# Two-layer transformer block: inverse softmax sums in fp32r parts, a maxima bank for the last scores, the last span inverted from PSUM, rows of ones by GpSimd

### What is the reference?

```python
def attention(h, W_qkv, b_qkv, W_proj, b_proj):       # 16 heads, D = 18
    q, k, v = split((h @ W_qkv + b_qkv).reshape(B, N, 3, 16, 18))
    attn = softmax(einsum('bqhd,bkhd->bhqk', q, k) * 18 ** -0.5)
    return einsum('bhqk,bkhd->bqhd', attn, v).reshape(B, N, 288) @ W_proj + b_proj

x = x + gate_msa * attention(modulate(layernorm(x)))
x = x + gate_mlp * mlp(modulate(layernorm(x)))        # layer 1: experts weighted by a top-2 gate
```

### What does the change do?

- The inverse of the sums is split by VectorE into a rounded fp32r part and the rest (a copy and a subtraction behind the reciprocal). The parts go by two DMAs to rows 18 and 19 of each 32, and the spread is one fp32r matmul with a selection matrix that picks both rows. The fp32 spread before it runs as two matmul instructions in the trace.
- In the steps that have no maxima left (the last 11 of 128), the fourth score block goes into a bank of the maxima ring, so each step has four banks for scores, and the heads are taken in order 0, 1, 2, 3.
- The last span isn't inverted over the two DMAs: TensorE spreads the sums themselves by the fp32 selection matrix, VectorE takes the reciprocal of 128 x 512 from PSUM, then multiplies.
- GpSimd fills the K tiles with ones (whole tiles, 128 x 2048) ahead of the loads of keys into them; the tile of ones and its DMAs are gone. TensorE has no wait on ones any more.
- The loads of the first group are issued by GpSimd's queue instead of the SP queue; the loads of group 2 wait until the first row of maxima has landed.
- The selection matrix of two rows is built by GpSimd in the first stage.

```diff
--- before.py
+++ after.py
@@ -127,6 +127,7 @@
         sc = sb("sc", [CK, NK, B], F32)
         ones = sb("ones", [B, P], F32)
         pick = sb("pick_entry", [B, B, P], F32)
+        both = sb("both_rows", [P, P], F32)
         w = [sb(f"w_ada{l}", [CK, NK, 6 * C], F32) for l in range(2)]
         brow = [sb(f"b_ada_rows{l}", [B, 6 * C], F32) for l in range(2)]
         arow = [sb(f"ada_rows{l}", [B, 6 * C], F32) for l in range(2)]
@@ -184,6 +185,14 @@
             nc.gpsimd.affine_select(out=v, in_=v, compare_op=ALU.not_equal, fill=1.0, base=-D,
                                     pattern=[[-32, HG], [0, 32]], channel_multiplier=1).then_inc(sel_ready, 1)
             pool.wait_ge(sel_ready, 1)
+            nc.gpsimd.tensor_copy(both[:], T.sel[:]).then_inc(sel_ready, 1)
+            pool.wait_ge(sel_ready, 2)
+            v = both[:].rearrange("p (j d) -> p j d", j=HG)
+            nc.gpsimd.affine_select(out=v, in_=v, compare_op=ALU.not_equal, fill=1.0, base=-D - 1,
+                                    pattern=[[-32, HG], [0, 32]], channel_multiplier=1).then_inc(sel_ready, 1)
+            pool.wait_ge(sel_ready, 3)
+            nc.gpsimd.tensor_copy(T.sel_parts[:], both[:]).then_inc(sel_ready, 1)
+            pool.wait_ge(sel_ready, 4)
 
         @block.scalar
         def _(act):
@@ -419,12 +428,6 @@
             eng.dma_start(K[rows, :, :].bitcast(F32), heads[1, k, i]).then_inc(sem, 16)
 
 
-def load_ones(sp, T, K, sem):
-
-    for i in range(2):
-        sp.dma_start(K[i * LANES + ROWS:i * LANES + ROWS + 2, :, :].bitcast(F32), T.ones_rows[:]).then_inc(sem, 16)
-
-
 QK_BANKS = 3
 
 
@@ -477,14 +480,6 @@
                             dst = T.qk_scr[b * GPB + hg, qk, :, off:off + r, ds(half * BLK, BLK)]
                             sp.dma_start(dst.rearrange("t r n -> r t n"), parts[c][r0:r0 + r, :, :].bitcast(F32)
                                          ).then_inc(stored[c], 16)
-                if b == 0:
-
-                    for c in range(QK_CHUNKS):
-                        sp.wait_ge(stored[c], 16 * pieces[c] * (HALVES + 1))
-                    sp.wait_ge(v_filled, 4)
-                    load_ones(sp, T, T.KS0, group_in)
-                    load_group(sp, T, 0, T.QS0, T.KS0, group_in)
-            sp.wait_ge(group_in, LOADS + 32)
             for c in range(QK_CHUNKS):
                 sp.wait_ge(stored[c], 16 * pieces[c] * (NBLK + 1))
 
@@ -494,9 +489,13 @@
             v = T.V[:].rearrange("p g k (j d) -> p (g k j) d", j=HG)
             nc.gpsimd.memset(v[:, :, D:D + 1], 1.0).then_inc(v_filled, 1)
             nc.gpsimd.memset(v[:, :, D + 1:32], 0.0).then_inc(v_filled, 1)
-            nc.gpsimd.memset(T.ones_rows[:], 1.0).then_inc(v_filled, 1)
+            nc.gpsimd.memset(T.KS0[:].bitcast(F32), 1.0).then_inc(v_filled, 1)
             nc.gpsimd.memset(T.wp[:, 0, :, :], 0.0).then_inc(v_filled, 1)
             pool.wait_ge(v_filled, 4)
+            for c in range(QK_CHUNKS):
+                pool.wait_ge(stored[c], 16 * pieces[c] * (HALVES + 1))
+            load_group(pool, T, 0, T.QS0, T.KS0, group_in)
+            pool.wait_ge(group_in, LOADS)
 
         @block.scalar
         def _(act):
@@ -599,7 +598,6 @@
 UNITS = HG * TPB
 PER_STEP = UNITS // KT
 AHEAD = 6
-HEAD_ORDER = (0, 2, 1, 3)
 TURN_LEAD, COPY_LAG, RECIP_LAG, SPREAD_LAG = 3, 1, 3, 6
 
 
@@ -614,6 +612,14 @@
 
     first = UNITS + AHEAD + PER_STEP * st
     return range(first, min(first + PER_STEP, SPANS * UNITS))
+
+
+TAIL = next(st for st in range(STEPS) if not units_of(st))
+
+
+def head_order(st):
+
+    return (0, 2, 1, 3) if st < TAIL else (0, 1, 2, 3)
 
 
 def span_turned(st):
@@ -667,13 +673,15 @@
         mrow = sb("neg_max_rows", [UNITS, 2, P], F32R)
         OZ = [sb(f"OZ{s}", [P, BLK], F32) for s in range(HALVES)]
         sums = [sb(f"sums{s}", [P, HG * BLK // P], F32) for s in range(HALVES)]
-        inv = [sb(f"inverse{s}", [P, HG * BLK // P], F32) for s in range(HALVES)]
-        RR = [sb(f"inverse_rows{s}", [P, BLK], F32) for s in range(HALVES)]
+        full = sb("inverse", [P, HG * BLK // P], F32)
+        inv = [sb(f"inverse_parts{s}", [P, 2, HG * BLK // P], F32R) for s in range(HALVES)]
+        RR = [sb(f"inverse_rows{s}", [P, BLK], F32R) for s in range(HALVES)]
+        last = sb("last_inverse", [P, BLK], F32)
         psS = banks("scores", 3)
         psM = banks("for_max", 2, 2)
         psO = banks("out", 1)[0]
 
-        ones_in = sem("ones_in")
+        ones_set = sem("ones_set")
         loaded = [sem(f"loaded{s}") for s in range(SLOTS)]
         m_loaded = [sem(f"m_loaded{half}") for half in range(HALVES)]
         scores_ready = sem("scores_ready")
@@ -687,10 +695,18 @@
         sums_in = [sem(f"sums_in{s}") for s in range(HALVES)]
         inv_ready = [sem(f"inv_ready{s}") for s in range(HALVES)]
         inv_in = [sem(f"inv_in{s}") for s in range(HALVES)]
+        inverted = sem("inverted")
+        last_inverse = sem("last_inverted")
         wp_in = sem("wp_in")
         wp_gated = sem("wp_gated")
 
         maxima, turned, divided = ring_counts()
+
+        def score_bank(st, n):
+
+            if st < TAIL or n < 3:
+                return psS[(HG * min(st, TAIL) + n) % 3][:]
+            return psM[st % 2][:, 1, :]
 
         block = ctx.enter_context(nc.Block())
 
@@ -716,10 +732,10 @@
                 if g == 0:
                     sp.wait_ge(rows_zero, HALVES)
                 sp.wait_ge(inv_ready[half], g + 1)
-                sp.dma_start(RR[half][rows, :], inv[half][:]).then_inc(inv_in[half], 16)
-
-            for s in range(1, SLOTS):
-                load_ones(sp, T, KS[s], ones_in)
+                for e in range(2):
+                    sp.dma_start(RR[half][slice(D + e, P, 32), :].bitcast(F32), inv[half][:, e, :].bitcast(F32)
+                                 ).then_inc(inv_in[half], 16)
+
             store_max(0)
             for j in range(HG):
                 for g in range(GPB):
@@ -732,17 +748,21 @@
                     turn_sums(span - 1)
                 if span + 1 < SPANS:
                     store_max(span + 1)
-            turn_sums(SPANS - 1)
             for half in range(HALVES):
-                sp.wait_ge(inv_in[half], 16 * GROUPS)
+                sp.wait_ge(inv_in[half], 32 * (GROUPS - half))
             sp.wait_ge(wp_in, 16 * (H + 1))
 
         @block.gpsimd
         def _(pool):
+            for s in range(1, SLOTS):
+                nc.gpsimd.memset(KS[s][:].bitcast(F32), 1.0).then_inc(ones_set, 1)
             for half in range(HALVES):
-                nc.gpsimd.memset(RR[half][:], 0.0).then_inc(rows_zero, 1)
+                nc.gpsimd.memset(RR[half][:].bitcast(F32), 0.0).then_inc(rows_zero, 1)
+            pool.wait_ge(ones_set, SLOTS - 1)
 
             for g in range(1, GROUPS):
+                if g == SLOTS - 1:
+                    pool.wait_ge(m_loaded[0], 64)
                 if g >= SLOTS:
                     pool.wait_ge(scores_ready, (g - SLOTS + 1) * HALVES * KT * HG)
                 load_group(pool, T, g, QS[g % SLOTS], KS[g % SLOTS], loaded[g % SLOTS])
@@ -765,9 +785,9 @@
             for st in range(STEPS):
                 if st >= 2:
                     act.wait_ge(pv_done, st - 1)
-                for n, j in enumerate(HEAD_ORDER):
+                for n, j in enumerate(head_order(st)):
                     act.wait_ge(scores_ready, HG * st + n + 1)
-                    nc.scalar.activation(PR[st % 2][:, j, :], psS[(HG * st + n) % 3][:], ACT.Exp, scale=SCALE
+                    nc.scalar.activation(PR[st % 2][:, j, :], score_bank(st, n), ACT.Exp, scale=SCALE
                                          ).then_inc(exp_done, 1)
                     if n == 0 and (span := span_behind(st, COPY_LAG)) is not None:
                         finish(span)
@@ -801,7 +821,12 @@
             def recip(span):
                 g, half = divmod(span, HALVES)
                 dve.wait_ge(sums_in[half], 16 * g + 16)
-                nc.vector.reciprocal(inv[half][:], sums[half][:]).then_inc(inv_ready[half], 1)
+                nc.vector.reciprocal(full[:], sums[half][:]).then_inc(inverted, 1)
+                dve.wait_ge(inverted, 2 * span + 1)
+                nc.vector.tensor_copy(inv[half][:, 0, :], full[:]).then_inc(inverted, 1)
+                dve.wait_ge(inverted, 2 * span + 2)
+                nc.vector.tensor_tensor(inv[half][:, 1, :], full[:], inv[half][:, 0, :].bitcast(F32), ALU.subtract
+                                        ).then_inc(inv_ready[half], 1)
 
             def divide(span):
                 nonlocal ring
@@ -810,6 +835,14 @@
                 nc.vector.tensor_tensor(T.O[:, g, half * BLK:(half + 1) * BLK], OZ[half][:], psM[ring % 2][:, 0, :],
                                         ALU.mult).then_inc(ring_read, 1)
                 ring += 1
+
+            def last_divide(span):
+                g, half = divmod(span, HALVES)
+                dve.wait_ge(ring_ready, ring + 1)
```

(35 more changed lines are left out.)

### What does the profiler show before the change?

The page is one execution under the profiler, slowest core; times in us unless marked ns, Lnnn a source line. Parts: engine busy times, 40 slices in busy tenths (PEclk is TensorE's granted clock), DMA queues, the critical chain, the costliest instruction groups (busy, mean ns, idle before and its releaser), DMA issues. The chain is left out here.

```text
span 1785.3 us, 25087 instructions
## 1 busy us (share of the span) xinstructions
PE 1582.0 (89%) x9016; PEld 999.5 (56%) x9016; DVE 1167.6 (65%) x1617; ACT 818.2 (46%) x1478; POOL 284.2 (16%) x337
## 2 busy tenths in 40 slices
PE   4858999999978898858999999987689999899998
PEld 1643333333326797643333333325479889789997
DVE  3628888888816354628888888805475665755554
ACT  0522777777764322532777777752422122222221
POOL 1014222220004000114222220004040220500000
PEclk9876999999999899986999999968799999999999
DMA  6365222220002000355222220002020010100000
GB/s 171 109 167 69 42 42 42 42 41 3 2 3 69 29 0 0 110 168 68 42 42 42 42 43 2 2 1 71 22 72 0 23 47 0 46 0 0 8 19 26
DMA packets 61129, 77.20 MB, mean 43 GB/s; under 512 B 29066, under 2 KB 41420, under 8 KB 61024
## 3 DMA queue, kind: packets, MB, share of 16 engines
q1 hardware_dynamic: 46264, 51.32, 10.2%
q0 software_dynamic: 14784, 24.82, 9.1%
HBM read 53.59 MB, written 21.23 MB: 42 GB/s over the span
## 5 line engine op out<-in xcount | busy, mean ns | idle before, releaser
L785 DVE TENSOR_REDUCE att_neg_max<-att_for_max 128x1 f32<-128x1024 f32 x512 | 603.3, 1220 | 97.5 <-PE att_for_max L848 95.5
L770 ACT ACTIVATE att_probs<-att_scores 128x512 f32<-128x512 f32 x1024 | 532.9, 604 | 263.0 <-PE att_scores L881 262.9
L892 PE MATMUL att_out<-att_probs,V 128*32 128x512 f32 x2048 | 282.1, 624 | 0.0
L881 PE MATMUL att_scores<-att_QS,att_KS 56*128 56x512 f32 x640 | 237.7, 462 | 32.6 <-ACT att_probs L770 32.6
L848 PE MATMUL att_for_max<-att_KS,att_QS 54*128 54x512 f32 x640 | 243.7, 464 | 0.0
L881 PEld LDWEIGHTS att_scores<-att_QS,att_KS 56*128 56x128 f32 x640 | 105.3, 189 | 218.5 <-ACT att_probs L770 169.8
L1297 DVE CAST mlp_hidden_parts<-heads_out 128x512 fp32r<-128x512 f32 x180 | 87.7, 487 | 195.6 <-ACT heads_out L1273 194.7
L1338 PE MATMUL mlp_hidden<-hT,w_parts 128*128 (+1 forms) x756 | 193.5, 401 | 12.8 <-POOLq L1257 8.2
L1273 ACT ACTIVATE heads_out<-mlp_hidden,b 128x512 f32<-128x512 f32 x108 | 74.4, 689 | 268.2 <-PE mlp_hidden L1338 268.2
L1349 PE MATMUL mlp_y<-w_parts,mlp_hidden_parts 128*128 128x288 f32 x1296 | 187.6, 297 | 9.6 <-DVE mlp_hidden_parts L1299 9.5
L848 PE MATMUL att_for_max<-KS,QS 54*128 54x512 f32 x384 | 164.2, 530 | 35.9 <-DMA att_KS<-ones_rows 27.5
(11 more groups left out here) (128 smaller groups left out, 1422.7 us busy)
## 6 DMA issues: line engine op xcount, KB each, us to landing
qk_halves<-qkv_qk_parts SPq DMA_DIRECT2D x40, 288.0 KB
att_QS<-qk_halves POOLq DMA_DIRECT2D x120, 72.0 KB, 4.7
att_KS<-qk_halves POOLq DMA_DIRECT2D x60, 144.0 KB, 4.9
heads_out<-in_L_cond_w_dram SPq DMA_DIRECT2D x9, 432.0 KB
qk_halves<-qkv_qk_parts SPq DMA_DIRECT2D x16, 216.0 KB
QS<-qk_halves POOLq DMA_DIRECT2D x48, 72.0 KB
KS<-qk_halves POOLq DMA_DIRECT2D x24, 144.0 KB
heads_out<-in_L_cond_w_dram SPq DMA_DIRECT2D x6, 576.0 KB
```

The source lines that it names most:

```text
L770: nc.scalar.activation(PR[st % 2][:, j, :], psS[(HG * st + n) % 3][:], ACT.Exp, scale=SCALE).then_inc(exp_done, 1)
L785: nc.vector.tensor_reduce(negm[half][:, c:c + 1], psM[ring % 2][:].rearrange("p a n -> p (a n)"), AX_X, ALU.max, negate=True).then_inc(rin ...
L881: nc.tensor.matmul(psS[(HG * st + n) % 3][:], KS[g % SLOTS][rows, p, k * P:(k + 1) * P], QS[g % SLOTS][rows, half, p, :], start=True, stop ...
L892: last = nc.tensor.matmul(psO[32 * j:32 * j + 32, :], T.V[:, g, k, 32 * j:32 * j + 32], PR[st % 2][:, j, :], start=(k == 0), stop=(k == KT ...
```

### What were the times without the change?

| what | value |
| --- | --- |
| median of 3 runs | 1778.12 us (1775.32 to 1782.32) |
| the profiled execution, its own time | 1787.09 us |
| its span in the profile | 1785.3 us |
| PE busy | 1582.0 us (89%) |
| DVE busy | 1167.6 us (65%) |
| ACT busy | 818.2 us (46%) |
| POOL busy | 284.2 us (16%) |
| mean granted TensorE clock | 0.934 |

### What was predicted before the run?

It took TensorE to pace attention, VectorE close behind. Gains of 14.5 + 12 + 3 + 5.5 + 18.5 + 3, about 56 us (42 us with layer 1's clock low), gave 1724 us, range 1711 to 1744.

### Did it help?

Change in run time: -3.3%.

The changed kernel takes 1720.21 us (median of 4, 1718.6 to 1724.26) against 1776.97 us before (median of 4, 1775.32 to 1782.32); the ratio is 0.967, 95% interval 0.9635 to 0.9704. The profiled execution takes 1720.81 us, its span is 1719.0 us, the mean granted clock 0.947.

The account below looks back on a forecast made before the run.

Parts of the forecast that it names:

- The start: Start of attention: first maxima, waiting 125.49 to 132.89 us for the DMA of ones, start at once; 14.5 us for both layers.
- The spread among reductions: 26 spreads among reductions: two passes of 1.13 us become one of about 0.25 us; 0.45 us each counted, 12 us.
- The spreads in the last steps: Four spreads in the last steps, which have no reductions: 0.85 us saved on each, 3 us.
- The fourth score bank in the last steps: Last 11 steps: ScalarE regains 0.5 of 0.60 us a step idled for a score bank; 5.5 us in each layer.
- The clock in layer 1: Tail of layer 1, 46 us against 33 in layer 0: gaps shrink, so the granted clock holds; 13 us.
- The last span: End of attention, copy to product: DMAs go, a 128x512 reciprocal of 3.3 us comes; net 1.5 us, 3 us for both.
- the first group's loads: Risk, strongest way to slower: on GpSimd's queue they hold up the end of both projection stages by 15 us each.

### Why was the prediction right, and where its steps missed?

The main cause is that attention lost waits and matmul time that its pacing engines stood behind. Over the two layers TensorE no longer waits some 7 us a layer for ones (14.5 us), the 26 spans among reductions lost 0.62 us of matmul time each (16 us), and the last steps of a layer, where ScalarE wanted a fourth score bank, are 7.3 us shorter at the same clock (14.6 us). A smaller part is that TensorE idles less in these last steps and the granted clock holds there. The forecast was 1724 us in a range of 1711 to 1744 us; the kernel takes 1720.2 us where it took 1777.0. The forecast's terms add up to 56 us, which from the 1778.1 us it started from gives 1722 us; where the other 2 us went it doesn't say.

- **The start (forecast 14.5 us for both layers): right.** The first maxima need no ones, yet TensorE waited for all ones to land, 7.4 and 7.1 us; the starts of the two layers are 7.2 and 7.3 us shorter. With ones set by DMA again and nothing else undone, the first maxima came 6.0 us later in both layers, the first finished span 6.2 and 7.9 us later, and the kernel took 1733.4 us. The 1.9 us over the wait in layer 1 go with a granted clock that stayed at 0.50 for 47.5 us of that stage instead of 35.6 us. GpSimd's 4.5 us of fills ahead of its loads delayed no reader, as forecast.
- **The spread among reductions (forecast 12 us, in truth 16.2 us): the mis-sized term.** The forecast took 0.85 us off each spread and gave half of it away to VectorE, which got a copy and a subtraction more. Both steps were wrong. The fp32r matmul holds TensorE for 0.43 us, not 0.25, and the two fp32 ones held it for 1.06, so 0.63 us was there to save; and nearly all of it arrived: a span fell by 0.62 us, from 22.66 to 22.04 us in layer 1. VectorE's two small operations (0.17 and 0.18 us) went into its idle time of 0.3 us a step: it ran four reductions back to back and was level again. With the fp32 spread alone put back the spans there are 22.67 us again, and the kernel took 1740.7 us. The step that failed was to treat idle time per step as a limit on each event; here an engine that idles 0.3 us in each of eight steps took 0.4 us in one place and caught up.
- **The spreads in the last steps (forecast 3 us): 0.5 us a layer, 1 us in all, if they alone are put back.** With the fourth bank ScalarE sets the pace there (9.9 us busy of 10), so TensorE's time is worth less. With the old three banks the two spreads of a layer were worth 1.3 us (42.5 to 41.2 us). Spreads and bank together gave 7.3 us a layer, and how it is split depends on which is put back first.
- **The fourth score bank in the last steps (forecast 5.5 us a layer): right, 6.0 and 6.3 us.** ScalarE waited 0.60 us a step for a fourth score that could only start when a bank came free. With the three banks put back the two tails took 41.2 and 41.5 us against 35.2 us.
- **The clock in layer 1 (forecast 13 us): right in the trace, too large for the median.** The kernel before was profiled twice, and in both traces the granted clock fell from 1.00 to 0.50 in the last steps of layer 1 and cost 13.1 us there (these steps and the three before them took 55.7 us beside 42.5 us in layer 0). In the changed kernel it holds in both layers. But in the kernel before the fall seems not to come in every execution: they spread over 1772 to 1795 us, the three shortest at a mean clock of 0.948 or more and the three longest at 0.935 or less, so the difference of the medians, 56.8 us, has less of it than that of the traces, 66.3 us. The cause was tested by filling the gaps of the old last steps with matmuls nobody reads: TensorE 97 to 98% busy instead of 83%, the last steps as long as at the full clock without them, and four executions within 1733.6 to 1738.7 us, mean clock 0.944 or more, where those with open gaps spread over 1734.6 to 1754.5 us with a mean clock down to 0.931. Added work shortened the median by 11.7 us; the two intervals still touch. Over all kernels, those with the old gaps scatter by 12 to 21 us and those without by at most 6 us. This is strong evidence that idle time in these steps lets the clock fall, and short of proof. The gaps didn't go away in the changed kernel: TensorE is busy for 90% of this stretch instead of 85%, with half as many gaps, but single ones of up to 0.98 us instead of 0.52 us. Which of these the clock follows no run shows. Why layer 0 kept its clock at the same 83% in all traces stays open, and so does where the clock was low in the untraced executions. The Trainium skill (TensorE: Matmul & The Clock Gate, "A second HAM failure mode: psum-queue depth-cycling") tells of a kernel that cycles PSUM banks, in which TensorE idles briefly between groups of matmuls and the clock swings between its two levels; by that rule the trace of before agrees, with one gap of 0.5 us in each step while three banks are cycled, though here the clock fell once and stayed down for 47.7 us, and in layer 0, with the same gaps, it held.
- **The last span (forecast 1.5 us a layer): the number right, 1.5 us in both layers; two thirds of it by a path that the forecast doesn't name.** Two DMA trips of about 1.8 us each went with a reciprocal of 0.25 us, and a reciprocal of 128x512 came. That one was estimated at 3.3 us from those of 4 and 16 columns (whose two figures give 3.4 to 3.6 us) and measured 3.36 us. These terms leave 0.5 us. The other 1.0 us is the clock: before, TensorE idled for 4.64 us during the DMA trips, the granted clock fell to 0.50, and the two matmuls of the last spread took 2.08 us; after, it idles for 0.72 us and they take 1.12 us at 1.00. No run took this part alone. The Trainium skill (VectorE: DVE Perf Modes, "First, the fixed hardware budget") says that the reciprocal is an iterative divide with a repeat count; the trace agrees that it is slow, 6.6 ns a column beside 1.3 ns for the product of the same size (0.69 us).
- **What the forecast left out: the projection stages.** It named the first group's loads, moved to GpSimd's queue, only as a risk. They were in fact a cost where they stood: they sat in the SP queue ahead of the stores of the next block, ScalarE could not overwrite its q and k parts and waited 8.4 and 8.7 us at one place in the two layers, where it waits 3.4 and 3.1 us in the changed kernel. With those loads alone put back that wait returned (7.5 us in each layer), the kernel took 1727.3 us, and the two stages took 165.9 us beside a mean of 161.7 us over the five kernels without it, which scatter by 4.4 us.

What the sections of the two traces show, the fall in layer 1 left out, is 14.5 us for the start, 16 us for the spreads among reductions, 14.6 us for bank and spreads in the last steps, 3 us for the last span and some 4 us for the projection stages, 52 us in all; the other 5 us of the 56.8 us are left to the fall of the clock and to scatter. The forecast had 43 us and 13 us for these. That its sum of 56 us came so close is in part luck: 8 us too much for the clock, against 4 us too little for the spreads among reductions and 4 us for the projection stages that it had at nothing.

### What carries over to other kernels?

Sum a change span by span from what its pacing engine is spared, and weigh small additions on a second engine against its idle time over the whole span, not over one step; here 0.35 us of them cost next to nothing. Look for waits that guard data which the first instructions do not read, and for loads that sit in a queue ahead of stores another engine waits for. Where TensorE works at some 80% with short gaps, read the granted clock in every such stretch and the scatter between executions: here filling the gaps with idle work took 11.7 us off the median and shortened no step. Put-backs from the changed kernel need not add up to the gain: here a bank and two spreads gave 7.3 us together, and 6.5 us when each was put back alone.

### What was not expected of the hardware?

- The granted clock fell to 0.50 with TensorE some 80% busy, in gaps of 0.51 us once a step (8.95 of 11.00 us from 1162 to 1173 us of the first trace), and did not rise again until 1220.2 us, 5 us past the end of attention, though TensorE was 92% busy from 1173 to 1208 us (32.31 of 35.00 us). In both traces of the kernel before it fell in layer 1 and not in layer 0.
- Two matmuls a step that nobody reads, 44 in all, cost nothing (tails of 41.3 and 41.6 us beside 41.2 and 41.5 us) and narrowed the scatter between executions from 20 to 5 us.
- At the start of attention the granted clock stood at 0.50 for 36 to 48 us in every trace, with TensorE 88% busy (31.26 of 35.62 us) in the shortest case and waiting mostly for VectorE. In the second layer it stood at 0.50 for 35.6 us of the stage in the changed kernel and for 41.5 us in the one with the first group's loads put back, and the first finished span came 1.8 us later there.
- In the trace of the changed kernel a 128-row fp32r matmul of 512 columns held TensorE for 0.43 us before the next one started, while three score matmuls of 56 rows that follow each other take 0.73 us from the first start to the last end.
